# Nearest-neighbour message passing: cyclic Gram rows, and column norms as two fp32r products

## The edit

Each Gram row now multiplies a cyclic choice of blocks: row 0 blocks 0 to 2, row 1 blocks 1 to 3, row 2 blocks 2 and 3, row 3 blocks 0 and 3 (384, 384, 256 and 256 columns). The transposed blocks change with it, and row 0 now has one too. In the last tile the rows come in the order 3, 0, 1, 2. The summed squares are split in a head (ScalarE) and a tail (VectorE for the first batch, GpSimd for the second), and the norms are two fp32r products instead of one in fp32. The queues of ScalarE, VectorE, GpSimd and TensorE are reordered around this. Declarations of semaphores are left out below.

```diff
--- before.py
+++ after.py
@@ -34,6 +34,12 @@
+
+    OWN = [slice(0, 3), slice(1, 4), slice(2, 4), slice(0, 4, 3)]
+    COPIED = [slice(P, 3 * P), slice(2 * P, 4 * P), slice(3 * P, 4 * P), slice(0, P)]
+
+    ENDING = [3, 0, 1, 2]
+
@@ -54,6 +60,8 @@
         squares = sb("squares", [P, B, CT, N])
+        sum_head = sb("sum_head", [P, B, N], FP32R)
+        sum_tail = sb("sum_tail", [P, B, N], FP32R)
         norms = sb("norms", [P, B, N])
@@ -70,7 +78,7 @@
         ident_bf = sb("ident_bf", [P, P], BF16)
-        ones = sb("ones", [P, P])
+        ones = sb("ones", [P, P], FP32R)
         taken_bf = sb("taken_bf", [P, P], BF16)
@@ -149,7 +159,7 @@
         def _(pool):
-            pool.memset(ones[:, :], 1.0).then_inc(consts_ready, 1)
+            pool.memset(ones[:, :].bitcast(FP32), 1.0).then_inc(consts_ready, 1)
             pool.memset(margin[:, :], -MARGIN).then_inc(consts_ready, 1)
@@ -162,12 +172,12 @@
-            def ranks(b):
+            def form_rank(b, i):
+                r = POOL_ROWS[b][i]
                 pool.wait_ge(norms_copied[b], 1)
-                for i, r in enumerate(POOL_ROWS[b]):
-                    pool.wait_ge(row_copied[b], i + 1)
-                    pool.tensor_tensor(rank[:, b, r, :], rank[:, b, r, :], norms[:, b, :],
-                                       ALU.subtract).then_inc(pool_rank_ready[b], 1)
+                pool.wait_ge(row_copied[b], i + 1)
+                pool.tensor_tensor(rank[:, b, r, :], rank[:, b, r, :], norms[:, b, :],
+                                   ALU.subtract).then_inc(pool_rank_ready[b], 1)
@@ -175,6 +185,11 @@
+
+            def sum_tails(b):
+                pool.wait_ge(sum_head_ready[b], 1)
+                pool.tensor_tensor(sum_tail[:, b, :], squares[:, b, 0, :], sum_head[:, b, :].bitcast(FP32),
+                                   ALU.subtract).then_inc(sum_tail_ready[b], 1)
@@ -194,16 +209,18 @@
             add_squares(0, 2, square_sums_ready[1])
+            wt_tails(0)
+            sum_tails(1)
             add_self(0, 0)
-            wt_tails(0)
+            first_tails(0)
             add_self(0, 1)
-            first_tails(0)
             add_self(0, 2)
+            add_self(0, 3)
             first_tails(1)
-            add_self(0, 3)
             add_self(1, 0)
-            ranks(1)
+            form_rank(1, 0)
             add_self(1, 1)
+            form_rank(1, 1)
             wt_tails(1)
@@ -216,17 +233,21 @@
-            def upper(b, r):
-
-                se.wait_ge(gram_done[b], r + 1)
-                se.activation(gram2[:, b, r, (r + 1) * P:N], gram[b][r][:, (r + 1) * P:N],
-                              ACT.Copy).then_inc(upper_copied[b], 1)
+            def own_copy(b, r):
+
+                cols = COPIED[r]
+                se.wait_ge(gram_done[b], ENDING.index(r) + 1)
+                se.activation(gram2[:, b, r, cols], gram[b][r][:, cols], ACT.Copy).then_inc(own_copied[b], 1)
...
                 for r in POOL_ROWS[b]:
-                    se.wait_ge(mirror_done[b], r)
+                    se.wait_ge(mirror_done[b], r + 1)
                     se.activation(rank[:, b, r, :], gram[b][r][:, :], ACT.Copy).then_inc(row_copied[b], 1)
+
+            def sum_heads(b):
+                se.wait_ge(square_sums_ready[b], 1)
+                se.activation(sum_head[:, b, :], squares[:, b, 0, :], ACT.Copy).then_inc(sum_head_ready[b], 1)
@@ -277,28 +298,30 @@
             xyz_heads(1, range(CT))
+            sum_heads(0)
+            square(1, 0)
+            square(1, 1)
+            own_copy(0, 3)
+            own_copy(0, 0)
             half_norms(0)
-            upper(0, 0)
-            square(1, 0)
-            upper(0, 1)
-            square(1, 1)
-            upper(0, 2)
+            own_copy(0, 1)
             square(1, 2)
+            own_copy(0, 2)
             square(1, 3)
...
             first_act_heads(0)
+            sum_heads(1)
             first_act(0)
...
             half_norms(1)
-            upper(1, 0)
-            upper(1, 1)
-            upper(1, 2)
+            for r in ENDING:
+                own_copy(1, r)
             se.wait_ge(consts_ready, 5)
...
             rows(1)
+            t_heads(0, FIRST)
             turned_copy(0, 1)
-            t_heads(0, FIRST)
             turned_copy(0, 2)
@@ -328,6 +351,11 @@
+            def sum_tails(b):
+                ve.wait_ge(sum_head_ready[b], 1)
+                ve.tensor_tensor(sum_tail[:, b, :], squares[:, b, 0, :], sum_head[:, b, :].bitcast(FP32),
+                                 ALU.subtract).then_inc(sum_tail_ready[b], 1)
+
@@ -336,9 +364,7 @@
                         ve.wait_ge(norms_copied[b], 1)
-                        ve.wait_ge(upper_copied[b], 1)
-                    else:
-                        ve.wait_ge(mirror_done[b], r)
+                    ve.wait_ge(mirror_done[b], r + 1)
                     ve.tensor_tensor(rank[:, b, r, :], gram[b][r][:, :], norms[:, b, :],
@@ -389,7 +415,9 @@
             add_squares(0, 2, square_sums_ready[0])
-            xyz_tails(1, range(CT))
+            xyz_tails(1, [0])
+            sum_tails(0)
+            xyz_tails(1, [1, 2, 3])
             for r in range(NT):
@@ -413,10 +441,14 @@
         def _(pe):
+            def blocks(row, own):
+                return row.rearrange("p (m n) -> p m n", m=NT)[:, own, :]
+
...
                 left_part, right_part = ((xyz_head, xyz_head), (xyz_head, xyz_tail), (xyz_tail, xyz_head))[i]
-                mm = pe.matmul(gram[b][r][:, r * P:N], left_part[:, b, c, r * P:(r + 1) * P],
-                               right_part[:, b, c, r * P:N], start=(c == 0 and i == 0), stop=(c == CT - 1 and i == 2))
+                mm = pe.matmul(blocks(gram[b][r][:, :], OWN[r]), left_part[:, b, c, r * P:(r + 1) * P],
+                               blocks(right_part[:, b, c, :], OWN[r]),
+                               start=(c == 0 and i == 0), stop=(c == CT - 1 and i == 2))
                 if c == CT - 1 and i == 2:
@@ -428,15 +460,17 @@
-                pe.wait_ge(upper_copied[b], min(r + 1, NT - 1))
-                for q in range(r):
+                pe.wait_ge(own_copied[b], (2, 3, 4, 4)[r])
+                for q in ((3,), (0,), (0, 1), (1, 2))[r]:
                     tr = pe.transpose(gram[b][r][:, q * P:(q + 1) * P], gram2[:, b, q, r * P:(r + 1) * P],
...
             def column_norms(b):
-                pe.wait_ge(square_sums_ready[b], 1)
-                pe.matmul(norms_ps[b][:, :], ones[:, :], squares[:, b, 0, :], start=True,
+                pe.wait_ge(sum_head_ready[b], 1)
+                pe.matmul(norms_ps[b][:, :], ones[:, :], sum_head[:, b, :], start=True, stop=False)
+                pe.wait_ge(sum_tail_ready[b], 1)
+                pe.matmul(norms_ps[b][:, :], ones[:, :], sum_tail[:, b, :], start=False,
                           stop=True).then_inc(norms_done[b], 1)
@@ -510,8 +544,10 @@
             pe.wait_ge(consts_ready, 5)
+            gram_tiles(0, 3, ENDING[:3])
             column_norms(0)
-            gram_tiles(0, 3)
+            gram_tiles(0, 3, ENDING[3:])
+            mirror(0, 0)
             gram_tiles(1, 0, [0])
@@ -524,14 +560,14 @@
             column_norms(1)
-            gram_tiles(1, 3)
+            gram_tiles(1, 3, ENDING)
+            mirror(1, 0)
             pe.wait_ge(wt_tail_ready, 1)
...
             t_start(0, FIRST, 0)
-            mirror(1, 1)
-            mirror(1, 2)
-            mirror(1, 3)
+            for r in range(1, NT):
+                mirror(1, r)
             t_rest(0, FIRST, 0)
...
             pe.wait_ge(t_tail_ready[0], H)
```

More of the change, by code:

```diff
@@ L100, in knn_message_passing @@
         gram_done = [sem(f"gram_done{b}") for b in range(B)]
-        upper_copied = [sem(f"upper_copied{b}") for b in range(B)]
+        own_copied = [sem(f"own_copied{b}") for b in range(B)]
         mirror_done = [sem(f"mirror_done{b}") for b in range(B)]
@@ L106, in knn_message_passing @@
         square_sums_ready = [sem(f"square_sums_ready{b}") for b in range(B)]
+        sum_head_ready = [sem(f"sum_head_ready{b}") for b in range(B)]
+        sum_tail_ready = [sem(f"sum_tail_ready{b}") for b in range(B)]
         norms_done = [sem(f"norms_done{b}") for b in range(B)]
```

## The program it belongs to

```python
K, NUM_BLOCKS, SLOPE = 8, 4, 0.01
# xyz (2, 512, 512), points (2, 256, 512), w_center = w_neighbor = (2, 256, 256)
sq = jnp.sum(xyz * xyz, axis=1)
d2 = sq[:, :, None] + sq[:, None, :] - 2.0 * jnp.einsum('bdn,bdm->bnm', xyz, xyz)
_, idx = jax.lax.top_k(-d2, K)
idx_t = jnp.transpose(idx, (0, 2, 1))[:, None, :, :]
for i in range(NUM_BLOCKS):
    shortcut = points
    p = jnp.where(points >= 0, points, SLOPE * points)
    g = jnp.take_along_axis(p[:, :, None, :], idx_t, axis=3)
    c = jnp.einsum('oi,bin->bon', w_center[i], p)
    gn = jnp.einsum('oi,bikn->bokn', w_neighbor[i], g)
    points = (c + gn.sum(axis=2)) / (K + 1.0) + shortcut
```

## The kernel as it stood

| what | value |
|---|---|
| time, median of 3 (lowest to highest) | 82.01 us (81.65 to 82.3) |
| profiled execution: its time | 80.91 us |
| its span | 79.1 us |
| TensorE matmul (PE) busy | 75.4 us (95%) |
| TensorE weight load (PEld) busy | 65.6 us (83%) |
| VectorE (DVE) busy | 59.9 us (76%) |
| ScalarE (ACT) busy | 41.0 us (52%) |
| GpSimd (POOL) busy | 17.8 us (23%) |
| chain of waits that ended last | PE 74%, POOL 12%, ACT 3%, issue 3%, DMA 3% |

### Its profile

The page is one execution under the profiler, slowest core; times in us unless marked ns, Lnnn a source line. Parts: engine busy times, 40 slices in busy tenths (PEclk is TensorE's granted clock), DMA queues, the critical chain, the costliest instruction groups (busy, mean ns, idle before and its releaser), DMA issues.

```text
span 79.1 us, 1195 instructions
## 1 busy us (share of the span) xinstructions
PE 75.4 (95%) x457; PEld 65.6 (83%) x457; DVE 59.9 (76%) x99; ACT 41.0 (52%) x73; POOL 17.8 (23%) x29
## 2 busy tenths in 40 slices
PE   3999999999999999999999999999999999999980
PEld 1389969998899977688999888999888899988870
DVE  1079997999699999399994799995679999274440
ACT  6399949999769595922265033372533226320000
POOL 6200001999999991000000000000000000000000
PEclk9999999999999999999999999999999999999999
DMA  0999990002303333000000000000000000003333
GB/s 25 306 364 376 381 380 25 8 0 55 78 2 64 66 70 66 0 0 8 4 0 0 0 0 0 0 0 0 8 0 0 0 0 0 0 0 128 137 133 133
DMA packets 6213, 5.57 MB, mean 70 GB/s; under 512 B 3520, under 2 KB 4288, under 8 KB 6208
## 3 DMA queue, kind: packets, MB, share of 16 engines
q1 hardware_dynamic: 6208, 5.51, 21.8%
HBM read 3.67 MB, written 1.05 MB: 60 GB/s over the span
## 4 chain that ended last, share of the span: by engine, by line
PE 74%; POOL 12%; ACT 3%; issue 3%; DMA 3%; DVE 1%; POOLq 0%
PE bank L456 22%; PE bank L482 19%; PE bank L487 19%; PE bank L418 8%; POOL act_tail L188 5%; PE bank L502 4%; POOL squares L162 4%; DMA left_t<-left 3%; POOL left L177 2%; ACT squares L217 1%; PE bank L439 1%; POOL wt_tail L181 1%; ACT gram L222 1%; ACT mix L237 1%; PE bank L447 1%
## 5 line engine op out<-in xcount | busy, mean ns | idle before, releaser
L482 PE MATMUL bank<-mix,t_tail 128*128 128x512 f32 (+2 forms) x68 | 17.8, 384 | 0.2 <-ACT mix L237 0.2
L487 PE MATMUL bank<-mix,t_head 128*128 128x512 f32 (+2 forms) x68 | 17.6, 381 | 0.0
L456 PE MATMUL bank<-wt_tail,act_head 128*128 128x256 f32 x64 | 16.5, 285 | 0.0
L456 PE MATMUL bank<-wt_head,act_head 128*128 128x256 f32 x64 | 16.4, 283 | 0.0
L270 ACT ACTIVATE act_head<-feat 128x512 fp32r<-128x512 f32 x12 | 7.6, 632 | 16.8 <-DVE feat L368 16.8
L487 PEld LDWEIGHTS bank<-mix,t_head 128*128 128x128 f32 x68 | 12.4, 188 | 2.3
L482 PEld LDWEIGHTS bank<-mix,t_tail 128*128 128x128 f32 x68 | 12.2, 188 | 2.6 <-issue 0.3
L361 DVE TENSOR_TENSOR t_tail<-bank,t_head 128x512 fp32r<-128x512 f32 x16 | 10.7, 687 | 4.2 <-ACT t_head L263 4.1
L456 PEld LDWEIGHTS bank<-wt_tail,act_head 128*128 128x128 f32 x64 | 12.2, 191 | 0.2
L456 PEld LDWEIGHTS bank<-wt_head,act_head 128*128 128x128 f32 x64 | 12.2, 191 | 0.1
L263 ACT ACTIVATE t_head<-bank 128x512 fp32r<-128x512 f32 x16 | 9.3, 594 | 5.4 <-PE bank L456 4.7
(11 more groups left out here) (46 smaller groups left out, 84.9 us busy)
## 6 DMA issues: line engine op xcount, KB each, us to landing
xyz<-ctx_dram SPq DMA_DIRECT2D x8, 256.0 KB, 3.6
feat<-x_dram SPq DMA_DIRECT2D x2, 512.0 KB, 6.9
out_dram<-feat SPq DMA_DIRECT2D x3, 256.0 KB, 2.0
wt<-wt_dram SPq DMA_DIRECT2D x1, 512.0 KB, 5.7
out_dram<-feat SPq DMA_DIRECT2D x1, 192.0 KB, 1.9
left_t<-left SPq DMA_TRANSPOSE x6, 2.4
out_dram<-feat SPq DMA_DIRECT2D x1, 64.0 KB, 1.6
```

The lines of the kernel that those rows point to most:

```text
L456: mm = pe.matmul(t_ps[b][m % H][:, j * D:(j + 1) * D], left_part[:, b, t, m * P:(m + 1) * P], right_part[:, layer, t, :], start=(start and ...
L482: pe.matmul(ps[:, cols], t_tail[:, b, m, t * P:(t + 1) * P], mix[:, b, m, cols], start=(m == 0), stop=False)
L487: mm = pe.matmul(ps[:, cols], t_head[:, b, m, t * P:(t + 1) * P], mix[:, b, m, cols], start=False, stop=(m == NT - 1))
```

## A guess before measuring

TensorE was taken to bound the kernel, busy 75.4 of 79.1 us; of 1.5 us saved there, most would be lost at the second norms, leaving 0.1 to 0.3: 81.7 us, within 80.7 and 82.5 in 8 of 10 cases.

## Measured

The kernel now needs 0.71% more time.

Over 12 runs each, the kernel after takes 82.03 us (81.61 to 82.58) and the one before 81.78 us (80.92 to 82.30); the ratio is 1.0071, 95% interval 1.0038 to 1.0105. By this ratio, which leaves out the executions that count as slow, it is slower by 0.7%, about 0.6 us; the two medians lie only 0.25 us apart.

What follows compares the result with a forecast made beforehand.

Steps and rivals of the forecast that it cites:

- a saving of 1.5 us: On TensorE: eight Gram sets at about 1.78 instead of 1.87 us save 0.7, two norms save 0.4 each.
- the estimated 0.70: In TensorE's Gram sets: cost in us of the 512-column row, estimated from the steps between rows.
- The wait at the second norms: TensorE there near 18.4 us, GpSimd's sum tail ready near 19.5, so TensorE stands for about 1 us.
- Its sum for that tail: On GpSimd: squares end near 14.3 us, then two additions, weight tail and sum tail at 1.3 us each; ready near 19.5.
- the second batch's rows: On VectorE: the rows of the second batch arrive about 1 us later, into slack.
- The step that failed: Before TensorE's first mixed product: the wait of 0.17 us can go, because GpSimd adds the self block earlier.
- The case that the prediction named for the slower side: Late sum tail delays second batch's norms, self additions and ranks; TensorE stands before its first update, 1 us more: 83.0 us.

## Review

### Why the prediction was wrong

Predicted were 81.7 us (80.7 to 82.5) and a gain of 0.1 to 0.3 us. Measured is a loss: 82.03 us against 81.78 in the medians, 0.7% by the ratio (1.0071, 1.0038 to 1.0105). The time fell inside the range, which is several times wider than the effect; the direction was wrong.

**The main cause.** The change takes about 1.6 us of TensorE's own work away and puts more than that into the queues that feed it, GpSimd's above all. Between the last square and the first self addition (the operation that marks the point itself in a row) GpSimd now also makes the sum tail (1.28 us), and then, behind the first activation tails (2.55 us), three self additions in one run. Each lets a DMA transpose start, and those go one by one, about 1.25 us each to issue. The last block lands 5.06 us after its addition (24.41 to 29.47 us) instead of 2.41 (25.40 to 27.81), and TensorE stands 1.01 us before its first mixed product, the first that needs these blocks, instead of 0.17. From that product on, the traces of before and after take the same 50.4 us. With one of those self additions put ahead of the activation tails, and nothing else changed, the ratio to the kernel before fell from 1.0071 to 0.9966; with the second batch's norms back in one fp32 product, and so no sum tail on GpSimd, to 0.9950; with both sum tails out to 0.9846. So the split of the norms, 0.28 us cheaper on TensorE each time that its two products run back to back (0.58 instead of 0.86), costs the kernel 2.2% as it is ordered here, and the cyclic rows with the new orders alone gain 1.5%.

**TensorE's own work: forecast nearly right.** The prediction had a saving of 1.5 us: 0.09 us for each of eight Gram sets and 0.4 us for each of the norms. Measured are 0.16 us a set (1.92 to 1.76; the row of 512 columns costs 0.74, not the estimated 0.70) and 0.28 us for the norms, in sum 1.8 us, less 0.24 us that the transposes of the first batch cost more, a term that the prediction left out. The sets were sized too low, the norms too high and the transposes not at all; that the sum still came near is luck.

**The wait at the second norms: near in size, half right in cause.** It forecast that TensorE stands about 1 us there for GpSimd's sum tail. The trace shows 0.68 us, put down to VectorE's third rank; GpSimd's sum tail ended at 20.36, too late as well. Its sum for that tail was right in the steps: four operations of 1.3 us after the last square, which ended at 15.11 us in this trace and not at 14.3. With the second batch's split alone TensorE stood 0.66 us for the sum tail, with the first's alone 0.67 us for the rank.

**Missed: VectorE's ranking of the first batch.** The prediction spoke only of the second batch's rows, 1 us late into slack. In the trace the first rank starts at 15.24 us instead of 12.36. About 1.1 us of it is the input, which came late in this execution (6.37 us for the third head instead of 5.23). The rest is the wait for the sum head (0.58), the sum tail itself (about 0.6), less 0.57 us that VectorE stood idle before the first rank in the kernel before, and a collision: one xyz tail took 1780 ns instead of 686 while GpSimd's first addition, which the new ScalarE order lets start before VectorE is done, ran. This is the second queue, not the first: with the collision taken away by a wait on GpSimd the ranking began 1.05 us earlier and the kernel was no faster (ratio 1.0147; that edit also held GpSimd's additions back by 0.4 us, and the first mixed product moved by about that). With the sum tail out of GpSimd's queue, though, or with one self addition moved ahead, the chain of waits runs through the ranking on VectorE.

**The step that failed.** "After that only the wait of 0.17 us before the first mixed product can go, because GpSimd adds the self block earlier." The addition did come 1.0 us earlier, and the wait grew to 1.01 us. An earlier addition is no earlier block where three of them leave together into a queue that takes about 1.25 us for each. The case that the prediction named for the slower side, TensorE standing once more before its first update, is what happened, but through the first batch's blocks and not through the second batch's rows. It put 83.0 us on it, 1 us above the median of 82.03.

**How far the two traces can be compared.** They lie 1.66 us apart at the first mixed product, more than the times do. Of this 0.68 us was there at the second Gram set, and that start differs by execution. From the second Gram set to the first mixed product TensorE needed 22.58 us before and 23.56 after, 22.35 with one self addition moved ahead, 22.00 without GpSimd's sum tail and 21.30 without both sum tails: the measured ratios tell the same story. How much the late input adds behind that point, through ScalarE and GpSimd, and why it was late, is not shown.

### What to carry to other kernels

Before work is moved from the busiest engine to "idle" ones, follow the queue of each receiving engine to the next thing that the busiest one waits for; here 0.28 us saved on TensorE was paid with 1.3 us in a queue whose end TensorE needs. Where small operations each release a DMA, spread them: of three in a row the last one waited 1.8 us for the two issues ahead. And when two queues are nearly equally late, mending one can show nothing (VectorE's here) or only a part (GpSimd's: 1.2 of the 2.2%); take both out once to see what the cause is worth.

### What the runs showed of the hardware

An xyz tail on VectorE and an addition of squares on GpSimd, each with two inputs in SBUF, held each other up, and the one that started second paid. In the kernel after, VectorE's tail took 1780 ns instead of 686 beside GpSimd's addition of 1.35 us. In the kernel without the split, GpSimd started 0.9 us earlier in the trace, while VectorE's tails were running, and there GpSimd paid, with 1799 ns instead of 1302 (view of the squares on GpSimd, minimum, median and maximum in ns):

```profile
L172 POOL TENSOR_TENSOR squares<-squares x3: 1296/1302/1799, 11.9 to 15.9; 128x512 f32<-128x512 f32 x3
```

The Trainium skill says so in "SBUF — State Buffer", section "Who interferes with whom": a VectorE instruction with two SBUF inputs contends with a GpSimd instruction that reads SBUF, and which one issues first decides which one blocks. These two traces agree. The ranks, which read one input from PSUM, took 0.68 us beside GpSimd's additions in the traces of before and after alike.

A DMA transpose of a 128 x 512 bf16 block took 1.19 to 1.43 us to issue on SyncE's queue; alone it landed in 2.4 us, as the third of three in a row in 3.25.
